# Softmax sums of one attention chunk moved from TensorE to VectorE, and work ahead of the retention layer placed anew

### What is the reference?

```python
def _L0_attn_ref(x, Wq, Wk, Wv, Wo):
    Q = x @ Wq; K = x @ Wk; V = x @ Wv            # x (4, 4096, 1024), head size 128
    logits = jnp.einsum('bqd,bkd->bqk', Q, K) * d_k ** (-0.5)
    logits = jnp.where(causal, -jnp.inf, logits)
    attn = jax.nn.softmax(logits, axis=-1)
    return jnp.einsum('bqk,bkd->bqd', attn, V) @ Wo
...
x = _layernorm(x + _L0_attn_ref(x, ...))          # causal attention
x = _layernorm(x + _L0_ffn_ref(x, Wr, A, Bw))     # gated low-rank experts
x = _layernorm(x + _L1_attn_ref(X=x, ...))        # retention: (Q K^T * D) V, decay 0.99
x = _layernorm(x + _L1_ffn_ref(x, ...))           # silu(x Wg^T) * (x Wu^T), then Wd
```

### What was edited?

The sums of chunk 4 are no longer taken by products with ones: VectorE copies the first probability tile of the chunk to an f32 tile and adds the other 19 to it, and four f32 products with ones reduce the result at a place of their own. ScalarE's exponential of step n now also waits until VectorE has read the tile of step n-4. Chunks 5 to 7 stay with GpSimd. Besides, nearly all constants for the places ahead of retention are changed: R0 goes from 117 to 112, chunk 4 runs in places 48 and 49 (before 47 to 49), chunk 2 in 14 to 19 (before 15 to 25), and some evictions change between VectorE and ScalarE (`EV_V`, `OT_V`, `XE_V`, `ME_V`).

```diff
--- before.py
+++ after.py
@@ -33,39 +33,39 @@
 
 
 
-R0 = 117
-BEGIN = (0, 7, 15, 27, 47, 61, R0 + 22, R0 + 91)
-DONE = (4, 9, 26, 47, 50, R0 - 5, R0 + 81, R0 + 145)
-PROJ = (None, (3, 3, 5), (9, 10, 14), (20, 22, 26), (30, 38, 42), (53, 56, 61), (R0 - 2, R0 + 3, R0 + 22), (R0 + 77, R0 + 86, R0 + 87))
-FLUSH = {4: (DONE[4] + 4, DONE[4] + 4), 5: (DONE[5] + 6, DONE[5] + 6), 7: (DONE[7] + 2, DONE[7] + 2)}
-NSUM = 5
-RS = (None, None, None, None, None, DONE[5] + 18, DONE[6] + 2, DONE[7] + 0)
+R0 = 112
+BEGIN = (0, 5, 14, 25, 48, 59, R0 + 22, R0 + 88)
+DONE = (3, 6, 20, 48, 50, R0 - 5, R0 + 81, R0 + 148)
+PROJ = (None, (3, 5, 5), (7, 7, 11), (18, 22, 24), (28, 35, 41), (52, 54, 57), (R0 - 4, R0 - 1, R0 + 22), (R0 + 75, R0 + 85, R0 + 87))
+FLUSH = {4: (DONE[4] + 4, DONE[4] + 4), 5: (DONE[5] + 6, DONE[5] + 6), 7: (DONE[7] + 2, DONE[7] + 4)}
+NSUM = 4
+RS = (None, None, None, None, DONE[4] + 9, DONE[5] + 17, DONE[6] + 0, DONE[7] + 0)
 NP = R0 + 8 * NG
-WO = (-42, -42, -39, -37, -37, -35, -34, -33)
+WO = (-44, -42, -39, -37, -37, -35, -34, -33)
 LN1 = -32
 MID = -21
 BS = (-19, -19, -17, -17, -12, -12, -11, -10)
 LN2 = (-15, -9)
-LN3 = (-24, -22, -19, -13)
+LN3 = (-27, -21, -19, -12)
 LN3_0 = tuple(NP + i for i in LN3)
 LN3_H = ((14, 22), (4, 14), (7, 19))
-WO_0 = (22, 22, 24, 29, 30, 34, 40, 48)
-LN1_0 = (25, 52)
-GATES = (32, 38, 43, 45, 48)
-GATHER = 58
-AS_0 = 64
-MID_0 = 74
-BS_0 = (77, 79, 83, 85, 93, 93, 94, 94)
-LN2_0 = (89, 100)
-M_AT = (57, 63, 65, 73, 86, 89, 92, 94, 96, 102, 104, 105, 108, 111, 114, 115)
-X1_P = (69, 62, 60, 72, 68, 67, 58, 62)
-X2_P = (97, 106, 102, 104, 104, 112, 102, 106)
-SH_W = (-10, -4, 0, 0, 0, 0, 0, 0)
-SH_B = (0, 0, 0, 0, 0, 0, 0, 1)
-EV_V = (1, 0, 0, 1, 0, 0, 0, 0, 1, 1, 0, 0, 0, 1, 1, 1, 0, 0, 1, 1, 0, 0, 0, 1)
-OT_V = (1, 1, 1, 1, 0, 1, 0, 0)
-XE_V = (1, 1, 1, 1, 1, 1, 0, 0, 0, 0, 0, 1, 0, 1, 0, 0)
-ME_V = (0, 1, 0, 0, 0, 1, 1, 0, 1, 1, 0, 1, 0, 1, 1, 0)
+WO_0 = (16, 16, 17, 17, 19, 21, 28, 40)
+LN1_0 = (22, 49)
+GATES = (28, 29, 37, 40, 41)
+GATHER = 55
+AS_0 = 60
+MID_0 = 71
+BS_0 = (74, 77, 78, 80, 85, 85, 89, 89)
+LN2_0 = (84, 97)
+M_AT = (56, 60, 62, 70, 82, 84, 85, 88, 91, 95, 98, 101, 103, 106, 108, 110)
+X1_P = (66, 59, 57, 68, 65, 64, 58, 57)
+X2_P = (92, 101, 97, 99, 97, 107, 97, 101)
+SH_W = (-12, -4, 0, 0, 0, 0, 1, 0)
+SH_B = (-4, 0, 0, 0, 0, 0, 0, 1)
+EV_V = (1, 0, 0, 1, 0, 0, 0, 1, 1, 1, 0, 0, 0, 1, 1, 1, 1, 0, 1, 1, 0, 0, 0, 0)
+OT_V = (1, 1, 1, 1, 0, 0, 0, 0)
+XE_V = (1, 0, 1, 1, 1, 1, 1, 0, 0, 1, 0, 1, 1, 1, 1, 0)
+ME_V = (0, 1, 0, 1, 1, 1, 1, 1, 0, 1, 0, 0, 0, 0, 1, 0)
 SPLIT = (1,)
 GATHER_H = 15
 
@@ -103,7 +103,8 @@
     return RS[w]
 
 
-RS_FREE = FLUSH[NSUM - 1][1] + 2
+NSV = 5
+RS_FREE = FLUSH[4][1] + 2
 SC_FREE = FLUSH[NW - 1][1] + 8
 
 
@@ -413,8 +414,8 @@
                        (len(r_order()) - (len(r_order()) - 3 - len(r_order(SC_FREE))) // 6 * 6 - 3, 6)))
         m_ring = Ring(pb[3:5], [sem(f"m_mm{i}") for i in range(2)],
                       [sem(f"m_ev{i}") for i in range(2)], m_order(), ((0, 2),))
-        sc_mm, ex_sb, acc_sb, pv_mm, ot_sb, rinv_sb = map(
-            sem, ("sc_mm", "ex_sb", "acc_sb", "pv_mm", "ot_sb", "rinv_sb"))
+        sc_mm, ex_sb, acc_sb, accv_sb, pv_mm, ot_sb, rinv_sb = map(
+            sem, ("sc_mm", "ex_sb", "acc_sb", "accv_sb", "pv_mm", "ot_sb", "rinv_sb"))
         bn1, ln1_mv, ln1_rs, ln1_nb, x1_sb = map(sem, ("bn1", "ln1_mv", "ln1_rs", "ln1_nb", "x1_sb"))
         bn2, ln2_mv, ln2_rs, ln2_nb, x2_sb = map(sem, ("bn2", "ln2_mv", "ln2_rs", "ln2_nb", "x2_sb"))
         y3_sb, bn3, ln3_mv, ln3_rs, ln3_nb, x3_sb = map(
@@ -552,7 +553,10 @@
                 mm.then_inc(pv_mm, 1)
 
             def rowsum(k):
-                t.wait_ge(acc_sb, first_step(k + 1) - first_step(NSUM))
+                if k < NSV:
+                    t.wait_ge(accv_sb, first_step(k + 1) - first_step(NSUM))
+                else:
+                    t.wait_ge(acc_sb, first_step(k + 1) - first_step(NSV))
                 m_ring.wait_free(t, ("rs", k))
                 for j in range(4):
                     mm = t.matmul(m_ring.bank(("rs", k))[:, j:j + 1], acc[k % 2][:, 128 * j:128 * (j + 1)],
@@ -868,8 +872,10 @@
                     s.wait_ge(sc_mm, n + 1)
                     if n >= 4:
                         s.wait_ge(pv_mm, n - 3)
-                    if n >= first_step(NSUM) + 4:
-                        s.wait_ge(acc_sb, n - 3 - first_step(NSUM))
+                    if n >= first_step(NSV) + 4:
+                        s.wait_ge(acc_sb, n - 3 - first_step(NSV))
+                    elif n >= first_step(NSUM) + 4:
+                        s.wait_ge(accv_sb, n - 3 - first_step(NSUM))
                     s.activation(pt[n % 4][:, q0:512], pb[n % 2][:, q0:512], AF.Exp,
                                  scale=SCALE_QK).then_inc(ex_sb, 1)
                 for w in range(NW):
@@ -1209,6 +1215,20 @@
                         if w >= 4:
                             (m_ring if w > 4 else r_ring).wait_filled(v, ("wo", w - 4, 3, 1))
                         v.tensor_copy(oT[w], pb[2][:]).then_inc(ot_sb, 1)
+                for k, j in steps_at(p):
+                    n = first_step(k) + j
+                    q0 = max(0, 128 * (j - 4 * k))
+                    if not NSUM <= k < NSV:
+                        continue
+                    v.wait_ge(ex_sb, n + 1)
+                    a = acc[k % 2][:, q0:512]
+                    if j == 0:
+                        if k >= NSUM + 2:
+                            m_ring.wait_filled(v, ("rs", k - 2))
+                        v.tensor_copy(a, pt[n % 4]).then_inc(accv_sb, 1)
+                    else:
+                        v.wait_ge(accv_sb, n - first_step(NSUM))
+                        v.tensor_tensor(a, a, pt[n % 4][:, q0:512], OP.add).then_inc(accv_sb, 1)
                 for key in r_groups(p):
                     group(key)
                 for w in range(NW):
@@ -1334,7 +1354,7 @@
                     n = first_step(k) + j
                     q0 = max(0, 128 * (j - 4 * k))
                     pr = pt[n % 4]
-                    if k < NSUM:
+                    if k < NSV:
                         continue
                     g.wait_ge(ex_sb, n + 1)
                     if j == 0:
@@ -1342,7 +1362,7 @@
                             m_ring.wait_filled(g, ("rs", k - 2))
                         g.tensor_copy(acc[k % 2], pr).then_inc(acc_sb, 1)
                     else:
-                        g.wait_ge(acc_sb, n - first_step(NSUM))
+                        g.wait_ge(acc_sb, n - first_step(NSV))
                         a = acc[k % 2][:, q0:512]
                         g.tensor_tensor(a, a, pr[:, q0:512], OP.add).then_inc(acc_sb, 1)
             g.wait_ge(pv_mm, first_step(NW))
```

### What does the profiler show before the change?

The page is one execution under the profiler, slowest core; times in us unless marked ns, Lnnn a source line. Parts: engine busy times, 40 slices in busy tenths (PEclk is TensorE's granted clock), DMA queues, the critical chain, the costliest instruction groups (busy, mean ns, idle before and its releaser), DMA issues.

```text
span 1028.2 us, 16078 instructions; the slowest of 8 cores (1026.3 to 1029.0 us)
## 1 busy us (share of the span) xinstructions
PE 998.4 (97%) x5231; PEld 487.1 (47%) x5331; DVE 438.4 (43%) x814; ACT 405.4 (39%) x655; POOL 141.5 (14%) x158
## 2 busy tenths in 40 slices
PE   5999999999999999999999999999999999999997
PEld 4555444454544444445444444444444444444443
DVE  2243848565748383844621333234232433222123
ACT  3567645655546565543611313233122313121111
POOL 3122600323123332011020100000000000000000
PEclk9999999999999999999999999999999999999999
DMA  9999854454495537779999473232022201210001
GB/s 171 154 124 205 137 135 113 114 109 118 99 198 121 138 83 166 147 124 206 174 165 177 66 141 113 82 83 62 1 82 62 72 11 48 76 42 1 1 31 71
DMA packets 124686, 108.54 MB, mean 106 GB/s; under 512 B 83776, under 2 KB 100288, under 8 KB 124608
## 3 DMA queue, kind: packets, MB, share of 16 engines
q1 hardware_dynamic: 102816, 69.04, 26.7%
q0 software_dynamic: 21648, 38.29, 23.9%
q10 hardware_dynamic: 144, 0.20, 0.1%
HBM read 95.46 MB, written 25.17 MB: 117 GB/s over the span
## 4 chain that ended last, share of the span: by engine, by line
PE 95%; DVE 2%; issue 1%; DMA 1%; ACT 1%; POOL 0%; DVEq 0%; ACTq 0%; POOLq 0%
PE pb L768 32%; PE pb L781 16%; PE pb L685 11%; PE pb L692 5%; PE pb L718 5%; PE pb L632 5%; PE pb L699 3%; PE pb L542 3%; PE pb L527 3%; PE pb L675 2%; PE pb L465 2%; PE pb L713 2%; PE pb L627 1%; PE pb L617 1%; PE pb L470 1%
## 5 line engine op out<-in xcount | busy, mean ns | idle before, releaser
L768 PE MATMUL pb<-arena 128*128 128x512 bf16 x1504 | 330.3, 379 | 1.7
L768 PEld LDWEIGHTS pb<-arena 128*128 128x128 bf16 x1536 | 150.3, 98 | 181.0
L781 PE MATMUL pb<-arena 128*128 128x512 bf16 (+2 forms) x778 | 165.7, 372 | 0.7
L1250 DVE SCALAR_TENSOR_TENSOR arena<-pb,arena 128x512 bf16<-128x512 f32 x96 | 65.9, 691 | 222.7 <-PE pb L768 186.3
L933 ACT ACTIVATE arena<-pb 128x512 bf16<-128x512 f32 x96 | 56.4, 597 | 215.9 <-PE pb L768 215.8
L685 PE MATMUL pb<-arena 128*128 128x512 bf16 x498 | 119.2, 379 | 0.8
L781 PEld LDWEIGHTS pb<-arena 128*128 128x128 bf16 x792 | 76.6, 98 | 89.6
L1347 POOL TENSOR_TENSOR arena<-arena 128x512 f32<-128x512 f32 (+3 forms) x81 | 89.3, 1103 | 150.6 <-ACT arena L873 147.5
L970 DVE BATCH_NORM_STATS2 st<-arena 128x6 f32<-128x512 f32 x160 | 102.9, 685 | 10.7 <-DVE arena L1073 2.8
L873 ACT ACTIVATE arena<-pb 128x512 bf16<-128x512 f32 (+2 forms) x144 | 78.4, 558 | 31.0 <-PE pb L527 19.0
L685 PEld LDWEIGHTS pb<-arena 128*128 128x128 bf16 x512 | 49.8, 98 | 58.4 <-issue 0.5
(11 more groups left out here) (150 smaller groups left out, 899.6 us busy)
## 6 DMA issues: line engine op xcount, KB each, us to landing
arena<-x SPq DMA_DIRECT2D x7, 2048.0 KB, 11.0
arena<-wgu POOLq DMA_DIRECT2D x23, 512.0 KB, 15.4
x2d<-arena SPq DMA_DIRECT2D x32, 256.0 KB, 2.7
y<-arena SPq DMA_DIRECT2D x15, 512.0 KB, 2.9
arena<-xT POOLq DMA_DIRECT2D x6, 1024.0 KB, 25.3
arena<-wdT POOLq DMA_DIRECT2D x3, 2048.0 KB, 33.0
od<-arena SPq DMA_DIRECT2D x32, 128.0 KB
arena<-od SPq DMA_DIRECT2D x16, 256.0 KB
```

Of the source, the lines that this page charges most:

```text
L768: mm = t.matmul(bank[:], wsb[:, ch, :], x3T[q % 2][:, ch, :], start=(ch == 0), stop=(ch == 7))
L781: mm = t.matmul(pb[b][:, 0:hi - lo], hs[h][:, 128 * j:128 * (j + 1)], wd_blk[h // 8][:, h % 8, lo:hi], start=(h == 0), stop=(h == NH - 1))
L1250: v.scalar_tensor_tensor(hs[h], pb[2 * (h % 4) + 1][:], INV127, hs[h], OP.mult, OP.mult).then_inc(hs_sb, 1)
```

### How fast was the old version?

| | |
|---|---|
| time, median of 3 | 1030.81 us |
| the profiled execution | 1031.23 us, span 1028.2 us |
| PE busy | 998.4 us (97%) |
| DVE busy | 438.4 us (43%) |
| ACT busy | 405.4 us (39%) |
| POOL busy | 141.5 us (14%) |
| granted TensorE clock of the cores | 0.998 to 1.000 |
| chain that ended last | PE 95%, DVE 2%, issue, DMA and ACT 1% each |

### Faster or slower?

Run time stayed within half a per cent, up by 0.38%.

With the change the kernel takes 1034.36 us (median of 6, 1033.78 to 1035.21) against 1030.74 us of the kernel before, measured again beside it: a ratio of 1.0038, 95% interval 1.0028 to 1.0049. It is 3.6 us slower. Ratios leave out disturbed executions, which are the highest of some of the lists.

What follows compares the result with a forecast made beforehand. TensorE was taken to bound nearly everywhere, with ScalarE's exponentials right behind in chunk 4. From 1030.8 us, chunk 4 added 1.2 (0.8 + 1 - 0.6) and the new places took off 3: 1029.0 us, range 1024.5 to 1034 us.

Steps and rivals of the forecast that it cites:

- The new places: Around chunk 4's softmax: 1.6 us of open TensorE waits and packing recover part of 4.7 us; 3 us allowed as gain.
- The removed products: Chunk 4's steps: 75 records, 4.7 us of TensorE, go, but exponentials hold the step at 0.60 us; 0.6 us gained.
- The row sum: Chunk 4: one added row sum on TensorE costs 0.79 us.
- VectorE's additions: Chunk 4: 20 f32 operations at 0.68 us, nearly 14 us against the exponentials' 12; perhaps 1 us reaches TensorE.
- The way to the other side: VectorE's additions come behind its other work, exponentials wait for probability tiles, retention's first products start later: about 1034 us.

### Why was the prediction wrong?

The kernel got 3.6 us slower because its new places, which were to pay for the rest, gained nothing: with them alone, and the sums still on TensorE, it took 1034.58 us against 1030.42 us. Moving the sums couldn't pay either. The products that it removes were nearly free: with 70 of the 75 left out at the old places and nothing in their place the kernel took 1030.86 us against 1031.08 us, a ratio of 0.9998. And what takes their place costs time. The two halves don't add up: alone they cost 4.2 and 5.6 us, together 3.6 us. On cores whose clock never fell, the way from the first score product to the first product of the last feed-forward grew by 3.3 us (503.0 to 506.3 us). The places alone make 1.1 us of that (504.1 us), and the sums on VectorE the other 2.2 us: chunk 4 takes 0.9 us more from its first to its last score, and the row sum 0.87 us.

**The new places, forecast as 3 us gained: this step failed.** The prediction held that open waits and packing would give back part of 4.7 us of removed TensorE time. No row priced the new order; the 3 us were an allowance. Measured alone, the places cost 4.2 us, in two ways. Between the two products named above they take 1.1 us more on cores with full clock, and one new wait stands in that stretch, 0.6 us of TensorE for VectorE's copy that empties the bank of x1's transposes. And TensorE's clock fell to its half level for some 3.4 us at a time. In the full change one core shows it as a granted clock of 0.67 over five us, (1 - 0.67) x 5 us / 0.5 = 3.3 us. With the places alone that happened on five of eight cores around chunk 4, on three at 178 to 184 us, and each fall took about 2.1 us. In the full change it happened on two cores, which needed 1.0 and 1.4 us more than the median of the others. The profiled execution of the kernel before has none before its last microseconds. The time is that of the slowest core, so a fall on one core is enough.

**The removed products, 0.6 us gained: the mechanism held.** The prediction said that the exponentials pace chunk 4's steps and the products fill TensorE's spare time. Left out alone, they gave 0.2 us, which is no measurable change, and 0.5 us on cores with full clock (502.5 against 503.0 us). But the 4.7 us it took as their cost was their summed busy time, in which each counts while it is in the pipeline. On the kernel before, four of them start at 76.38 us and the next score product at 76.48 us:

```profile
76.38 0.24 PE L550 MATMUL pb<-ones_b,arena 128*128 128x1 bf16 x4
76.48 0.38 PE L527 MATMUL pb<-arena 128*128 128x512 bf16 x1
```

That is 0.10 us for four, or 25 ns each, so only about 1.9 us of TensorE's time (75 x 25 ns, an estimate) were there to recover, by packing or otherwise. The Trainium skill, "TensorE: Matmul & The Clock Gate", section "Wait — 56ns, not 53.3ns?", states that starts never come closer than about 25 ns however narrow the product; the trace agrees.

**The row sum, 0.79 us: right in size.** It took 0.87 us on the chain.

**VectorE's additions, 0.68 us each and 1 us of it felt: right in size.** They took 0.692 us, one every 0.80 us. Between the first and the last score of chunk 4 lie 13.6 us with the change and 12.7 us with the new places alone, both at full clock. Cutting the additions to 32 columns brought 0.5 us on cores with full clock (505.8 against 506.3 us between the two products named above).

**The way to the other side, additions behind VectorE's other work, 1034 us.** The time came out so, but not by this: in the change no other work of VectorE stands between the additions. It is what the sums do at the old places: there a residual and layer norm statistics stand between the additions, the exponentials wait 3.34 us, the clock falls on all eight cores, and the kernel takes 1035.98 us. The new places keep that work away, one reason why the two halves cost 4.2 and 5.6 us alone and only 3.6 us together.

**The clock.** No term or rival had it. The rows show it fall behind stretches in which TensorE waited (busy 3.39 of 5 us ahead of one fall, 1.71 of 5 us around another). But as empty a stretch often passed without a fall: busy 3.11 of 5 us on a core of the kernel before, 2.84 of 5 us on a core of the full change, both at full clock. So the waits aren't shown to be the cause, and what decides on which core the clock falls stays open.

What stays open besides: which of the new constants costs the 1.1 us, where the last 0.4 us of the 2.2 us lie, and why the places alone show more falls (five cores around chunk 4) than the full change (two). These numbers are from one profiled execution each. The timed ones bear them out only roughly: 3.2 cores an execution have a mean granted clock of 0.997 or less with the places alone, 1.2 with the change, 0.3 to 0.6 before.

### What carries over to other kernels?

Before work is moved off a busy engine, leave it out and put nothing in its place: that one run bounds the gain, and here it was about 1 us at most. Price a row of many narrow matmuls by the time from the first start to the start of what follows, not by their busy sum. When a change has two halves, run each alone: here neither half gained, and their costs didn't add up. And read the granted clock of every core, not of one, since the slowest core alone sets the time.

### What was not expected of the hardware?

- A fall of the clock to the half level lasted about 3.4 us (a granted clock of 0.67 over 5 us) and cost about 2.1 us a core with the places alone, 1.0 and 1.4 us with the change. It hit some cores and not others that ran the same program: around chunk 4, five of eight with the places alone, two with the change, all eight with the sums alone.
- With GpSimd adding, at 1154 ns an addition, five cores stood at a granted clock of 0.50 over all of 80 to 90 us, and the kernel lost 13.5 us against VectorE's 692 ns an addition. Part of that is a gather that GpSimd issued 27 us later, behind its additions: ScalarE waited 6.02 us for it.
- ScalarE's exponentials of chunk 4 came back to back while the products with ones were there (six in 3.67 us), and in pairs with a gap when they were gone in the changed kernel (two steps in 1.32 us).
